# Projecting the first states on the attention vectors: 16 sums on VectorE in place of 16 small products on TensorE

**Trace summary.** The page is one execution under the profiler, slowest core; times in us unless marked ns, Lnnn a source line. Parts: engine busy times, 40 slices in busy tenths (PEclk is TensorE's granted clock), DMA queues, the critical chain, the costliest instruction groups (busy, mean ns, idle before and its releaser), DMA issues.

```text
span 124.8 us, 1812 instructions; the slowest of 8 cores (122.4 to 124.8 us)
## 1 busy us (share of the span) xinstructions
PE 113.6 (91%) x556; PEld 91.6 (73%) x556; DVE 90.3 (72%) x276; ACT 69.4 (56%) x141; POOL 55.0 (44%) x76
## 2 busy tenths in 40 slices
PE   5699989999999999999999999999999689999920
PEld 4488978488857878788788888888866478798810
DVE  0145598636993697999968748487999869698881
ACT  4272956652586557567475545654429979412261
POOL 3032286996246457065938120400592622612251
PEclk9999999999999999999999999999999999999997
DMA  3899982000000000000000000000000000000013
GB/s 87 219 278 288 332 290 53 0 0 3 0 0 0 5 0 0 0 0 0 0 3 5 0 0 0 0 0 0 0 3 5 0 0 0 0 0 0 0 45 126
DMA packets 4041, 5.43 MB, mean 44 GB/s; under 512 B 960, under 2 KB 2368, under 8 KB 4032
## 3 DMA queue, kind: packets, MB, share of 16 engines
q1 hardware_dynamic: 4032, 5.33, 14.3%
HBM read 4.80 MB, written 0.52 MB: 43 GB/s over the span
## 4 chain that ended last, share of the span: by engine, by line
PE 72%; DVE 14%; issue 5%; DMA 4%; POOL 3%; POOLq 1%; ACT 0%; DVEq 0%
PE b_u L385 6%; PE b_u L377 4%; PE b_u L376 4%; PE b_u L375 4%; DMA a_raw_x<-in_adj 4%; PE b_t L369 3%; PE b_lin L447 3%; PE b_r L376 3%; PE b_r L375 3%; PE b_r L377 3%; PE b_z L375 3%; PE b_z L377 3%; PE b_z L376 3%; DVE att_x L966 2%; PE b_agg L271 2%
## 5 line engine op out<-in xcount | busy, mean ns | idle before, releaser
L1190 POOL TENSOR_TENSOR rstd_x<-ve_x,exps 128x2 f32<-128x2 f32 x8 | 6.0, 745 | 14.6 <-DVE ve_x L761 8.7
L638 ACT ACTIVATE uT_hi<-b_u 128x512 fp32r<-128x512 f32 x8 | 4.8, 598 | 10.5 <-PE b_u L377 7.8
L1236 POOL TENSOR_TENSOR hT_lo_y<-hT_y,hT_hi_y 128x512 fp32r<-128x512 f32 x4 | 5.2, 1309 | 12.2 <-ACT hT_hi_y L606 8.8
L653 ACT ACTIVATE rg<-b_r,half_b 128x512 f32<-128x512 f32 x8 | 5.5, 690 | 7.7 <-PE b_r L377 7.7
L1190 POOL TENSOR_TENSOR rstd_y<-ve_y,exps 128x2 f32<-128x2 f32 x8 | 5.6, 704 | 9.2 <-DVE ve_y L761 3.2
L658 ACT ACTIVATE zg<-b_z,half_b 128x512 f32<-128x512 f32 x8 | 5.5, 689 | 5.8 <-PE b_z L377 5.8
L447 PE MATMUL b_lin<-ones,ident 128*128 128x256 f32 x16 | 7.0, 588 | 1.4 <-POOL exps L1147 1.4
L894 DVE SCALAR_TENSOR_TENSOR rg<-rg,hb 128x512 f32<-128x512 f32 x8 | 5.5, 693 | 3.0 <-ACT rg L653 3.0
L1228 POOL TENSOR_TENSOR wh_lo<-whht,wh_hi 128x384 fp32r<-128x384 f32 x4 | 4.2, 1055 | 7.1 <-ACT wh_hi L586 7.1
L1236 POOL TENSOR_TENSOR hT_lo_x<-hT_x,hT_hi_x 128x512 fp32r<-128x512 f32 x4 | 5.1, 1286 | 4.5 <-ACT hT_hi_x L606 4.5
L910 DVE SCALAR_TENSOR_TENSOR ng<-zg,ng 128x512 f32<-128x512 f32 x8 | 6.1, 761 | 1.0 <-ACT ng L663 0.6
(11 more groups left out here) (341 smaller groups left out, 380.0 us busy)
## 6 DMA issues: line engine op xcount, KB each, us to landing
a_raw_x<-in_adj SPq DMA_DIRECT2D x4, 256.0 KB, 4.9
a_raw_y<-in_adj SPq DMA_DIRECT2D x4, 256.0 KB, 8.1
wiht<-in_wiht SPq DMA_DIRECT2D x1, 576.0 KB, 9.0
whht<-in_whht SPq DMA_DIRECT2D x1, 576.0 KB, 9.9
x_x<-in_x SPq DMA_DIRECT2D x1, 256.0 KB, 5.4
x_y<-in_x SPq DMA_DIRECT2D x1, 256.0 KB, 8.4
w1t<-in_w1t SPq DMA_DIRECT2D x1, 256.0 KB, 8.5
out<-xo_x SPq DMA_DIRECT2D x2, 128.0 KB, 1.9
```

Of the source, the lines that this page charges most:

```text
L653: nc.scalar.activation(rg[:], b_r[:], ACT.Tanh, bias=half_b[:, layer, 0:1], scale=0.25)\
L1190: nc.gpsimd.tensor_tensor(rstd[s][:, ts], ve[s][:, ts], exps[:, NT:NT + HT], ALU.pow)\
L1236: nc.gpsimd.tensor_tensor(hT_lo[s][:], hT[s][:], hT_hi[s][:].bitcast(F32), ALU.subtract)\
```

**Old kernel.**

- median of three runs: 126.75 us (126.37 to 126.87)
- profiled execution, span of the slowest core: 124.8 us (cores 122.4 to 124.8)
- TensorE matmul busy: 113.6 us, 91%
- VectorE busy: 90.3 us, 72%
- ScalarE busy: 69.4 us, 56%
- GpSimd busy: 55.0 us, 44%
- chain that ended last: PE 72%, DVE 14%
- two tensor_tensor_reduce of 128 x 128 in a row, start to start (13.33 and 13.54): 0.21 us

**Reference program.**

```python
x = _layernorm(x + _L0_gnn_ref(x, adj, k0))              # first states x1
# L1, four layers:  hw = h @ weight[i];  m = adj^T @ hw;  h = gru(m, h)
x = _layernorm(x + _L1_gnn_ref(x, adj, nodemask, ...))   # states after the GRU: norm(x1 + h)
# L2, attention over the states x:
h   = x @ W_pre
e_s = h @ a_snd            # = x @ (W_pre @ a_snd)
e_r = h @ a_rec            # = x @ (W_pre @ a_rec)
logits = leaky_relu(e_s[:, None] + e_r[None, :]), masked; softmax over axis 1; att @ h
x = _layernorm(x + L2);  x = _layernorm(x + L3)
```

**Change tried.** TensorE no longer multiplies x1 by wa_c. In step 1 it spreads each centred vector over all partitions with two transposes of a broadcast column into b_lin; ScalarE copies both (128 x 256) to wa_rows. At the end of steps 3 to 6, after the store of hT, VectorE runs four tensor_tensor_reduce (x1 tile times the vector's row, summed over the 128 channels), one step for each pair of graph and vector. The wait of VectorE's hT store on x1wa_done goes.

```diff
@@ -107,6 +107,7 @@
         deg3 = per_graph("deg3", [P, NT])
         root3 = per_graph("root3", [P, NT])
         ecol = per_graph("ecol", [P, 2, NT])
+        wa_rows = sb("wa_rows", [P, 2 * P])
         x1wa = per_graph("x1wa", [P, 2, NT])
         shift = per_graph("shift", [P, NT])
         state_shift = sb("state_shift", [P, NT])
@@ -143,7 +144,7 @@
         folded, wh_hi_ready, wg_hi_ready, wh_lo_ready, wg_lo_ready = (
             sem("folded"), sem("wh_hi_ready"), sem("wg_hi_ready"), sem("wh_lo_ready"), sem("wg_lo_ready"))
         wa_done, wa_ready = sem("wa_done"), sem("wa_ready")
-        x1wa_done, x1wa_ready = sem("x1wa_done"), sem("x1wa_ready")
+        x1wa_ready = sem("x1wa_ready")
         biases_ready = sem("biases_ready")
         loops_ready = sem("loops_ready")
         deg_ready, deg0_ready, deg3_ready = event("deg_ready"), event("deg0_ready"), event("deg3_ready")
@@ -284,19 +285,18 @@
                 pe.wait_ge(consts_ready, 6)
                 nc.tensor.matmul(b_lin[:, 10:12], centre[:], wa[:], start=True, stop=True).then_inc(wa_done, 1)
 
+            def attention_rows():
+
+                pe.wait_ge(wa_ready, 2)
+                for e in range(2):
+                    last = nc.tensor.transpose(b_lin[:, cols(e)], wa_c[:, e:e + 1].to_broadcast([P, P]), ident[:])
+                last.then_inc(wa_done, 1)
+
             def times_wa(bank, s):
 
                 for t in range(NT):
                     last = nc.tensor.matmul(bank[:, 2 * t:2 * t + 2], hT[s][:, cols(t)], wa_c[:], start=True, stop=True)
                 return last
-
-            def first_times_wa(s):
-                pe.wait_ge(hT_ready, s + 1)
-                if s == X:
-                    pe.wait_ge(wa_ready, 2)
-                else:
-                    pe.wait_ge(x1wa_ready, 1)
-                times_wa(b_lin, s).then_inc(x1wa_done, 1)
 
             def aggregate(kind, s, ks, lhs, rhs, ready):
 
@@ -456,7 +456,7 @@
 
                 pe.wait_ge(h_ready, STEPS - 1 + s)
                 if s == X:
-                    pe.wait_ge(x1wa_ready, 2)
+                    pe.wait_ge(wa_ready, 3)
                     pe.wait_ge(wg_lo_ready, L)
                 for h in HALVES:
                     for t in half(h):
@@ -528,8 +528,8 @@
             turn(0)
             step(0, after_u=[lambda: fold(0), lambda: l0_agg(Y, 1)], after_hn=[lambda: l0_lin(Y, 0), lambda: l0_lin(Y, 1)],
                  after_h=[attention_vectors], after_r=[centred_vectors],
-                 last=[lambda: first_times_wa(X), lambda: fold(1), lambda: turn(1)])
-            step(1, after_h=[lambda: turn(2)], last=[lambda: first_times_wa(Y), lambda: fold(2)])
+                 last=[lambda: fold(1), lambda: turn(1)])
+            step(1, after_h=[lambda: turn(2), attention_rows], last=[lambda: fold(2)])
             step(2, after_h=[lambda: turn(3)], last=[lambda: fold(3)])
             for q in range(3, STEPS - 1):
                 step(q, after_h=[lambda: turn(q + 1)])
@@ -618,11 +618,9 @@
                 act.wait_ge(wa_done, 2)
                 nc.scalar.activation(wa_c[:], b_lin[:, 10:12], ACT.Copy).then_inc(wa_ready, 1)
 
-            def first_times_wa(s):
-
-                act.wait_ge(x1wa_done, s + 1)
-                nc.scalar.activation(x1wa[s][:], b_lin[:, 0:2 * NT].rearrange("p (t e) -> p e t", e=2), ACT.Copy,
-                                     scale=0.5).then_inc(x1wa_ready, 1)
+            def attention_rows():
+                act.wait_ge(wa_done, 3)
+                nc.scalar.activation(wa_rows[:], b_lin[:, 0:2 * P], ACT.Copy).then_inc(wa_ready, 1)
 
             def l3_norm(s, h):
 
@@ -696,8 +694,8 @@
                 x0_rooted(Y, t)
             step(0, after_u=[lambda: split_wg(0), lambda: agg_copy("l0", Y, 0), lambda: agg_copy("l0", Y, 1)], after_hb=[attention_vectors],
                  after_r=[centred_vectors],
-                 last=[lambda: first_hT(Y), lambda: split_wh(1), lambda: first_times_wa(X), lambda: split_wg(1)])
-            step(1, last=[lambda: split_wh(2), lambda: first_times_wa(Y), lambda: split_wg(2)])
+                 last=[lambda: first_hT(Y), lambda: split_wh(1), lambda: split_wg(1)])
+            step(1, last=[lambda: split_wh(2), lambda: split_wg(2), attention_rows])
             step(2, last=[lambda: split_wh(3), lambda: split_wg(3)])
             for q in range(3, STEPS):
                 step(q)
@@ -909,13 +907,19 @@
                 dve.wait_ge(n_ready, q + 1)
                 w = tick(nc.vector.scalar_tensor_tensor(ng[:], zg[:], 1.0, ng[:], ALU.subtract, ALU.mult))
                 dve.wait_ge(dve_done, max(m, w))
-                if layer == 0:
-
-                    dve.wait_ge(x1wa_done, s + 1)
                 nc.vector.scalar_tensor_tensor(hT[s][:], qz[:], 0.5, ng[:], ALU.mult, ALU.subtract)\
                     .then_inc(h_ready, 1)
                 for piece in last:
                     piece()
+
+            def first_times_wa(s, e):
+
+                dve.wait_ge(wa_ready, 3)
+                for t in range(NT):
+                    last = nc.vector.tensor_tensor_reduce(
+                        out=picked[:, t, :], in0=x1[s][:, t, :], in1=wa_rows[:, cols(e)], scale=1.0, scalar=0.0,
+                        op0=ALU.mult, op1=ALU.add, accum_out=x1wa[s][:, e, t:t + 1])
+                last.then_inc(x1wa_ready, 1)
 
             def mask(s):
 
@@ -943,7 +947,7 @@
             def sum_times_wa(s):
 
                 dve.wait_ge(dve_done, terms_mark[s])
-                dve.wait_ge(x1wa_ready, s + 1)
+                dve.wait_ge(x1wa_ready, 2 * (s + 1))
                 terms_mark[s] = tick(nc.vector.tensor_tensor(ecol[s][:], ecol[s][:], x1wa[s][:], ALU.add))
 
             def attention_terms(s):
@@ -1075,9 +1079,10 @@
                  after_t=[lambda: norm_l0(Y, 1)], last=[half_masks, lambda: split_wg(1)])
             step(1, last=[lambda: split_wg(2)])
             step(2, after_u=[lambda: mask(X)], last=[lambda: split_wg(3)])
-            step(3, after_u=[lambda: mask(Y)])
-            for q in range(4, STEPS - 1):
-                step(q)
+            step(3, after_u=[lambda: mask(Y)], last=[lambda: first_times_wa(X, 0)])
+            step(4, last=[lambda: first_times_wa(X, 1)])
+            step(5, last=[lambda: first_times_wa(Y, 0)])
+            step(6, last=[lambda: first_times_wa(Y, 1)])
             step(STEPS - 1, after_u=[lambda: post_res(X, 0), lambda: post_res(X, 1)],
                  after_p=[lambda: state_times_wa(X), lambda: sum_times_wa(X)],
                  after_q=[lambda: attention_terms(X)])
```

**Estimate beforehand.** TensorE was taken as the bound from step 0 to step 7; -1.58 + 0.22 + 0.15 + 0.3 + 0.05 = -0.86 us gave 125.9 us, range 125.3 to 126.6.

**After the run.** The edit saved 0.69% of the run time.

The changed kernel took 125.17 us, median of 20 runs (124.55 to 127.09), beside 126.44 us for the kernel before on the same chip (20 runs); the ratio, taken from the undisturbed runs of both, is 0.9931, with a 95% interval of 0.9904 to 0.9957. What is compared is the stretch from step 0's weight load for b_r from uT_hi to the end of the last computing instruction (the store of the output behind it is left out): 92.41 us before, 91.70 us after (medians of eight cores; the cores spread over 0.07 us), that is -0.71 us.

The account below looks back on a forecast made before the run.

Parts of the forecast that it names:

- Removing the products of x1 and the vectors: TensorE, step 0 and end of step 1: eight passes with wa_c hold the chain 0.79 us each time, 1.58 us removed.
- The two transposes that spread the vectors: TensorE, step 1: two added transposes cost 0.22 us, as four take 0.44 us.
- 0.15 us of the first removal is lost: Step 1's hidden gate would start at 37.54, but GpSimd ends hT_lo_y only at 37.45, with a 0.19 us weight load behind.
- The four reductions at the end of step 3: VectorE: uT_lo would end near 65.1, TensorE loads the waiting weights at 64.87; stall 0.25 to 0.5 us, say 0.3.
- No stall after the sums of steps 4 and 5: VectorE idles 0.44 us ahead of uT_lo and its result has 0.8 us in hand, so no cost.
- 0.05 us at the residual after step 6: VectorE's reductions take up nearly all the idle time and 0.30 us ahead of the residual; 0.05 us on the path.
- The way to slower: Reductions take 0.48 us beside GpSimd's work, uT_lo late in steps 4 to 6, residual slips 1 us; 129.3 us.

**Why the prediction came out as it did: a smaller TensorE load, less what VectorE's lateness took.**

The kernel got 0.7% faster (ratio 0.9931, interval 0.9904 to 0.9957), and the forecast was 0.86 us, or 0.7%. The main cause is TensorE: it is the bound from step 0 to step 7, and the change takes two groups of eight passes (x1 tiles as weights, two columns moving) off it. With the 16 VectorE sums left out, and with them the first states' part of the attention terms, the kernel took 1.19 us less from step 0's b_r weight load to the end of the last computing instruction (92.41 to 91.22 us, on each core within 0.1 us); with the sums, 0.71 us less. So by the trace the gain is 0.15 us smaller than forecast. The ratio's interval, about 0.5 to 1.2 us, holds both values, and that the ratio came so close to the forecast is in part luck. The forecast's steps, one by one:

- **Removing the products of x1 and the vectors frees TensorE for twice 0.79 us, 1.58 us.** A little more at the end of step 1: 0.89 us (8.94 to 8.05 us between two b_r weight loads), the 0.79 us and 0.10 us because the fold of the next weights behind them takes 0.65 us in the chain in place of 0.75 us.
- **The two transposes that spread the vectors cost 0.22 us.** As forecast: 0.22 us in the chain.
- **0.15 us of the first removal is lost, because step 1's first hidden gate waits for GpSimd's hT_lo_y (the low part of Y's first state), which hangs on ScalarE.** The wait was named rightly, its size was too small. From step 0's b_r weight load to step 1's it took 0.27 us less, with the 0.22 us of the two transposes in it, so 0.49 us of 0.79 us were kept and 0.30 us lost. hT_lo_y ended where it had, 7.24 to 7.27 us after step 0's load, so the fold's 0.10 us fell into this wait as well; the gate's weight load began 0.11 us behind it. What hT_lo_y hung on at its end was not ScalarE: ScalarE's hT_y came 0.15 us earlier and GpSimd began 0.16 us earlier, but took 1.52 us in place of 1.36 us, beside VectorE's hT_x, which had not moved. TensorE's new wait of 0.22 us for VectorE's second half of x_y, ahead of the turn, was not foreseen; by the trace it lies under the gate's wait and costs nothing of its own. No run took either away. So TensorE's side was forecast at 1.58 - 0.22 - 0.15 = 1.21 us and measured at 1.19 us, but two of its terms missed by 0.10 and 0.15 us in opposite directions, which is luck.
- **The four reductions at the end of step 3 make uT_lo late and TensorE waits 0.3 us for it.** Right in mechanism and near in size. The four reductions take 0.85 us, uT_lo comes late, and the weight load slips 0.32 us (7.41 to 7.73 us), of which some 0.1 us comes back behind it; 0.22 us are left in the time. What was not seen is why the time in hand was short there: VectorE's ng took 1.25 us beside GpSimd's scaled bias of X, where it takes 0.69 us alone. With both of GpSimd's scaled biases moved later, ng took 0.69 us and the stall was gone with all sums in place.
- **No stall after the sums of steps 4 and 5, where VectorE idles 0.44 us ahead of uT_lo and its result has 0.8 us in hand.** This failed for step 4. The first stall put VectorE's rg (the reset gate's product) 0.2 us later against GpSimd's scaled bias of Y, which doesn't depend on that stall; before, rg began 0.1 us ahead of the bias and took 0.69 us, now the bias began 0.1 us ahead of rg, and rg took 1.49 us. hT_x, the sums behind it and uT_lo slipped, and the weight load waited again: 0.28 us. With Y's root of the degrees moved one place ahead, so that its bias ends before rg, the stall in step 4 was gone, and the first one stayed. After the sums of steps 5 and 6 there is no wait, as forecast (uT_lo 0.47 us ahead of the load).
- **0.05 us at the residual after step 6.** Nothing: from step 6's b_r weight load to step 7's it is 7.40 us in both traces, and from there to the end 35.53 and 35.51 us.
- **The way to slower: reductions of 0.48 us beside GpSimd's work.** Not seen; all 16 of them take 0.28 to 0.29 us, 0.21 us start to start.

So VectorE's part was forecast at 0.35 us and measured at 0.48 us, with the whole difference, and more, in the wait of step 4, where nothing had been forecast. Neither bias did harm in the kernel before: with both moved out of the way there, nothing changed (ratio 1.0003, 0.9966 to 1.0041). With both moved, the changed kernel took 0.9873 of the time before (0.9832 to 0.9914), 0.50 us less by the trace than the change as it stands.

The measured 125.17 us lies 0.7 us under the forecast 125.9 us, but the kernel before took 126.44 us beside it and 126.75 us in the runs that the forecast started from; 0.9931 of 126.75 us is 125.88 us.

**What to carry to other kernels.**

Work moved from the bound engine to an idle one costs nothing only while the idle engine's next result still comes ahead of the need, so read that margin step by step, and not on a step that looks typical: here it was 0.79 us in most steps and 0.60 us in the one where a GpSimd operation lay across VectorE's. A late result also moves the engine's own operations against a third engine's; here two operations began 0.1 us apart, and a shift of 0.2 us turned their order round. Once the moved work is in, look for the stretched operation that used to be free, and move its opponent to where it meets nothing; here that was where VectorE reads one of its inputs from PSUM.

**What the runs showed of the hardware.**

- VectorE's scalar_tensor_tensor with both inputs in SBUF (128 x 512) took 0.69 us alone, and 1.49 us when GpSimd's 1.04 us multiply had begun 0.10 us ahead of it; when VectorE began 0.11 us ahead it kept 0.69 us and GpSimd took 1.48 us. In both orders the one that came second took longer.
- A weight load that came 0.32 us late against the step before cost only 0.22 us for good: with TensorE held up once (only GpSimd's root of Y's degrees moved ahead), the next step's load came 7.29 us after it in place of 7.40 us.
- Eight passes with 2 moving columns and 128 x 128 fp32 weights held TensorE for 0.79 us, more than three passes with 512 columns in fp32r (0.70 us, 32.22 to 32.92 in the chain before), and the fp32 products behind them (the fold) took 0.75 us in place of 0.65 us.
- VectorE's uT_lo, a tensor_tensor with one input in PSUM, took 0.69 us although a GpSimd operation with two SBUF inputs had begun 0.02 us ahead of it.
